# Another order of the start, a joint transpose of both h tiles, and another end of the last sequence

### Which function is being tuned?

```python
def fake_quant(v):                       # int8 grid, one scale a row
    s = max(max(abs(v), axis=-1) / 127, 1e-8)
    return clip(round(v / s), -127, 127) * s

y = x[b] @ weight[ids[b]].T
h = layernorm(y, gamma, beta)
g = gelu(fake_quant(h) @ fake_quant(w1).T + b1)
out[b] = x[b] + fake_quant(g) @ fake_quant(w3).T + b3
```

### What does the change do?

The start is reordered on all five engines, the loads included. Sequence 0's x comes in two parts with its first weights between them. All nine first prep tiles are loaded, measured, rounded and transposed earlier; sequence 1's two first weight loads and its x are issued after them, and four pieces more of sequence 1 run before the first feed-forward product. TensorE runs 28 and 12 small products on a constant before its first two transposes. In all periods both h tiles are transposed one after the other into two banks and copied by one ScalarE operation. At the end VectorE takes from GpSimd the addition of b3 to the last x, and the scaling of the last but one sequence's output from ScalarE and GpSimd; the last gammas, betas, rescales and maxima stand in another order, and the x of the last sequence is loaded earlier.

```diff
@@ sync: start
-            load_first_x()
+            load_first_x((0,))
             sp.wait_ge(ids_loaded, 16)
             load_first_unit(0)
+            load_first_x((1,))
             load_first_unit(1)
             load_rows()
             load_first_unit(2)
-            load_prep((0,))
+            load_prep((0, 1, 2, 3, 5, 4))
+            load_first_unit(3, (1,))
+            load_prep((9,))
             load_first_unit(3, (0,))
-            load_prep((1, 2, 5, 3))
+            load_prep((7, 6, 8))
+            load_unit(1, 0)
             load_x(1)
-            load_first_unit(3, (1,))
-            load_prep((7, 4, 12, 8, 6))
             load_unit(1, 1)
-            load_prep((9,))
-            load_unit(1, 0)
-            load_prep((10,))
+            load_unit(1, 2)
+            load_unit(1, 3)
...
@@ tensor: h transposes, products, warm-up
-                transpose_tile(h_r[:, t, :], f_ps[:, 0], h_transposed)
+                transpose_tile(h_r[:, t, :], f_ps[:, t], h_transposed)
...
+            def warm(count):
+                for _ in range(count):
+                    pe.matmul(a_ps[:, 0, 0:P], ident_16[:], ident_16[:], start=True, stop=True)
...
+                if j < 2:
+                    warm((28, 12)[j])
                 pe.wait_ge(first_loaded[j], 16)
...
                 piece(p, 2, 0)
                 transpose_h(p - 1, 0)
+                transpose_h(p - 1, 1)
                 piece(p, 2, 1)
                 ffn1(p - 1, 0)
                 piece(p, 3, 0)
-                transpose_h(p - 1, 1)
                 piece(p, 3, 1)
                 ffn1(p - 1, 1)
@@ tensor: start
-            prepare((3, 4, 5, 6, 7, 8))
+            prepare((4, 5, 6))
             piece(1, 0, 0)
+            prepare((7, 8))
+            piece(1, 0, 1)
+            piece(1, 1, 0)
+            piece(1, 1, 1)
             scale_row(0)
-            piece(1, 0, 1)
+            piece(1, 2, 0)
+            piece(1, 2, 1)
             transpose_h(0, 0)
+            transpose_h(0, 1)
+            piece(1, 3, 0)
             ffn1(0, 0)
...
@@ scalar
-            def take_h(f, t):
+            def take_h(f):
-                act.wait_ge(h_transposed, TT * f + t + 1)
-                act.activation(q_t[:, t], transposed(f_ps[:, 0], I16), ACT.Copy).then_inc(h_t_ready, 1)
+                act.wait_ge(h_transposed, TT * (f + 1))
+                act.activation(q_t[:].rearrange("p t c k -> p (t c k)"),
+                               f_ps[:].bitcast(I16).rearrange("p h n -> p (h n)"), ACT.Copy).then_inc(h_t_ready, 1)
...
@@ gpsimd: end
-            residual_last(0)
...
-            residual_last(1)
...
             for t in range(TT):
-                finish(f, t)
+                pool.wait_ge(last_o_scaled, KH * (t + 1))
+                pool.wait_ge(x_b3_ready, TT * f + t + 1)
+                pool.tensor_tensor(o[:, t, :], o[:, t, :], x_res[:, t, :], ALU.add).then_inc(out_ready, 1)
@@ vector: end
+                for t in range(TT):
+                    residual_last(t)
                 last_statistics(0)
-                last_h(0)
+                last_gamma(0)
+                last_beta(0)
+                scales_h(LAST, 0, TT)
                 last_statistics(1)
-                rescale1(f, 0)
-                last_h(1)
-                rescale1(f, 1, t_ps[:, 0])
+                last_gamma(1)
+                rescale1_half(f, 0, 0, f_ps, a, 0)
+                last_beta(1)
+                rescale1_half(f, 0, 1, f_ps, a, 0)
+                scales_h(LAST, 1, TT + 1)
+                for half in range(KH):
+                    rescale1_half(f, 1, half, t_ps[:, 0], a, 1)
+                rescale1_half(LAST, 0, 0, t_ps[:, 1], a_last, TT)
                 scales_g(f, 0, a[:, 0, :], 0)
-                rescale1(LAST, 0, t_ps[:, 1], a_last, TT)
+                rescale1_half(LAST, 0, 1, t_ps[:, 1], a_last, TT)
+                scales_g(f, 1, a[:, 1, :], 1)
                 rescale_and_bias_half(0)
                 rescale_and_bias_half(1)
-                scales_g(f, 1, a[:, 1, :], 1)
+                scales_g(LAST, 0, a_last[:, 0], TT)
                 max_half(0)
-                scales_g(LAST, 0, a_last[:, 0], TT)
                 max_half(1)
...
+                for t in range(TT):
+                    for half in range(KH):
+                        finish_half(t, half, (a_ps[:], t_ps[:, 0])[t])
```

More of the change, by code:

```diff
@@ L203, in adaln_ffn_kernel @@
         last_scaled = sem("last_scaled")
+        last_o_scaled = sem("last_o_scaled")
         last_out_ready = sem("last_out_ready")
@@ L291, in load_residual, with load_first_x @@
                 sp.dma_start(x_res[:], src).then_inc(x_res_loaded, 16)
-            def load_first_x():
-                for half in range(CH):
+            def load_first_x(halves):
+                for half in halves:
                     cols = half_of(half)
@@ L341, in period @@
                     load_unit(p + 2, 0)
+                else:
+                    sp.wait_ge(x_transposed, LAST)
+                    sp.dma_start(x_last, x[LAST].rearrange("(t p) d -> p t d", p=P)).then_inc(x_last_loaded, 16)
                 store(p - 1, 0)
@@ L383, in _, with store_last @@
             period(LAST - 1)
-            sp.wait_ge(x_transposed, LAST)
-            sp.dma_start(x_last, x[LAST].rearrange("(t p) d -> p t d", p=P)).then_inc(x_last_loaded, 16)
             load_residual(LAST - 1)
+            def store_last(t, half):
+                sp.wait_ge(last_out_ready, KH * t + half + 1)
+                sp.dma_start(out[LAST, t * P:(t + 1) * P, half_of(half)], o_last[:, t, half_of(half)]
+                             ).then_inc(last_stored, 16)
             store(LAST - 1, 0)
+            store_last(0, 0)
             store(LAST - 1, 1)
[L389 to L393, removed]
+            store_last(0, 1)
+            store_last(1, 0)
+            store_last(1, 1)
             for t in range(TT):
@@ L481, in _ @@
                 pool.partition_broadcast(rows[:, k], rows_1[k]).then_inc(rows_ready, 1)
-            round_prep((0, 1, 2, 3))
+            round_prep((0, 1, 2, 3, 4, 5, 6, 7, 8))
             low_x(1, 0)
-            round_prep((4, 5, 6))
             normalisers_of(0)
-            round_prep((7, 8))
+            low_x(1, 1)
             scale_and_shift(0, 0)
             scale_and_shift(0, 1)
-            low_x(1, 1)
+            low_x(2, 0)
             add_b1(0, 0)
             round_prep((9, 10, 11, 12))
+            low_x(2, 1)
+            round_prep((13, 14, 15))
             add_b1(0, 1)
-            round_prep((13, 14, 15))
+            normalisers_of(1)
             residual(0)
-            low_x(2, 0)
-            normalisers_of(1)
-            low_x(2, 1)
             scale_and_shift(1, 0)
@@ L689, in _ @@
             split_first(8)
+            take_prep((0,))
             split_first(9)
-            take_prep((0,))
-            split_x(1, 0)
[L693 to L698, removed]
+            split_w(1, 0, 0)
+            take_prep((1,))
+            split_w(1, 0, 1)
+            take_prep((2, 3))
+            copy_y(0, 1)
+            take_prep((4,))
+            split_x(1, 0)
+            take_prep((5,))
+            split_w(1, 1, 0)
+            take_prep((6,))
+            split_w(1, 1, 1)
+            split_x(1, 1)
             normalise(0, 0)
-            split_w(1, 1, 0)
-            take_prep((6, 7, 8))
+            split_w(1, 2, 0)
+            take_prep((7,))
+            split_w(1, 2, 1)
             normalise(0, 1)
-            split_x(1, 1)
+            split_w(1, 3, 0)
+            take_prep((8,))
+            split_w(1, 3, 1)
+            copy_y(1, 0)
+            round_h(0, 0)
             take_scale_row(0)
[L705 to L708, removed]
+            split_w(2, 0, 0)
             round_h(0, 1)
-            split_w(1, 2, 1)
-            take_h(0, 1)
-            split_w(1, 3, 0)
+            split_w(2, 0, 1)
+            take_h(0)
+            split_x(2, 0)
+            split_w(2, 1, 0)
+            copy_y(1, 1)
+            split_x(2, 1)
             gelu(0, 0)
[L714 to L717, removed]
+            split_w(2, 1, 1)
+            take_prep((9, 10, 11, 12, 13))
+            round_g(0, 0)
+            take_prep((14,))
             gelu(0, 1)
[L719 to L723, removed]
+            split_w(2, 2, 0)
             take_prep((15,))
-            copy_y(1, 1)
-            round_g(0, 0)
+            normalise(1, 0)
             take_scale_row(1)
-            split_x(2, 1)
-            split_w(2, 1, 1)
-            normalise(1, 0)
             round_g(0, 1)
@@ L733, in _ @@
             normalise(1, 1)
-            both(2, 2)
+            split_w(2, 2, 1)
+            split_w(2, 3, 0)
+            round_h(1, 0)
             scale_ffn2(0, 0)
-            round_h(1, 0)
-            split_w(2, 3, 0)
+            split_w(2, 3, 1)
             take_g(0, 1)
-            split_w(2, 3, 1)
             round_h(1, 1)
```

(126 more changed lines are left out.)

42 lines of the change are left out of this document (14 added, 28 removed).

### What does the profiler show before the change?

The page is one execution under the profiler, slowest core; times in us unless marked ns, Lnnn a source line. Parts: engine busy times, 40 slices in busy tenths (PEclk is TensorE's granted clock), DMA queues, the critical chain, the costliest instruction groups (busy, mean ns, idle before and its releaser), DMA issues.

```text
span 388.7 us, 5553 instructions
## 1 busy us (share of the span) xinstructions
PE 336.1 (86%) x1732; PEld 227.5 (59%) x1760; DVE 287.2 (74%) x345; ACT 230.0 (59%) x241; POOL 278.2 (72%) x170
## 2 busy tenths in 40 slices
PE   2998816898788999999999999998999999997591
PEld 2786604666565666656665666565656666853240
DVE  1388539766797987788868886888688868388635
ACT  2244519653698747774777567756874777336460
POOL 1404329648559859995999599958996899778563
PEclk9999965999899999999999999999999999999897
DMA  7999998559549799829981999099909900440014
GB/s 251 369 259 332 188 203 197 147 113 208 164 100 217 180 272 219 160 75 293 222 166 57 286 220 192 37 291 217 208 3 287 235 18 0 160 166 1 0 56 162
DMA packets 49946, 67.33 MB, mean 173 GB/s; under 512 B 3078, under 2 KB 43014, under 8 KB 49930
## 3 DMA queue, kind: packets, MB, share of 16 engines
q1 hardware_dynamic: 49930, 67.14, 70.2%
HBM read 58.74 MB, written 8.39 MB: 173 GB/s over the span
## 4 chain that ended last, share of the span: by engine, by line
POOL 38%; issue 16%; PE 8%; DVE 6%; ACT 2%; POOLq 0%; ACTq 0%
POOL x_lo L446 7%; POOL y L421 7%; POOL o L429 6%; POOL x_res L437 6%; POOL a L441 4%; POOL y L423 4%; POOL o L432 3%; PE f_ps L1069 3%; PE t_ps L1069 1%; POOL rstd L407 1%; PE a_ps L1018 1%; DVE x_t L929 1%; PE a_ps L1019 1%; PE a_ps L1020 1%; DVE y L881 1%
## 5 line engine op out<-in xcount | busy, mean ns | idle before, releaser
L1018 PE MATMUL a_ps<-w_hi,x_hi 128*128 128x512 f32 x256 | 109.6, 428 | 2.0 <-ACT y L552 1.2
L1020 PE MATMUL a_ps<-w_hi,x_lo 128*128 128x512 f32 x256 | 101.8, 398 | 0.0
L1019 PE MATMUL a_ps<-w_lo,x_hi 128*128 128x512 f32 x256 | 101.8, 398 | 0.0
L1069 PE MATMUL f_ps<-w_q,q_t 128*128 128x512 bf16 x375 | 88.8, 380 | 5.7 <-ACT q_t L586 3.1
L763 DVE STREAM_TRANSPOSE t_ps<-w_nat 128x1024 f32<-128x1024 f32 x56 | 67.5, 1239 | 20.9 <-DMA w_nat<-in_L_cond_weight 20.6
L537 ACT ACTIVATE w_hi<-t_ps 128x1024 fp32r<-128x1024 f32 x56 | 57.2, 1023 | 31.4 <-DVE t_ps L763 30.3
L769 DVE TENSOR_TENSOR w_lo<-t_ps,w_hi 128x1024 fp32r<-128x1024 f32 x56 | 66.8, 1217 | 9.5 <-ACT w_hi L537 9.3
L1069 PEld LDWEIGHTS f_ps<-w_q,q_t 128*128 128x128 bf16 x400 | 37.1, 98 | 52.4 <-ACT q_t L586 6.4
L1018 PEld LDWEIGHTS a_ps<-w_hi,x_hi 128*128 128x128 f32 x256 | 49.6, 194 | 15.9 <-ACT y L552 3.1
L1020 PEld LDWEIGHTS a_ps<-w_hi,x_lo 128*128 128x128 f32 x256 | 49.2, 192 | 11.2
L1019 PEld LDWEIGHTS a_ps<-w_lo,x_hi 128*128 128x128 f32 x256 | 49.6, 194 | 9.1
(11 more groups left out here) (143 smaller groups left out, 456.1 us busy)
## 6 DMA issues: line engine op xcount, KB each, us to landing
w_nat<-in_L_cond_weight SPq DMA_DIRECT2D x112, 256.0 KB, 6.6
x_nat<-in_x SPq DMA_DIRECT2D x28, 256.0 KB, 9.9
x_res<-in_x SPq DMA_DIRECT2D x7, 1024.0 KB, 7.0
out<-o SPq DMA_DIRECT2D x14, 512.0 KB, 2.9
w_nat<-in_L_cond_weight SPq DMA_DIRECT2D x4, 512.0 KB, 7.0
w_q<-in_L_ffn_w SPq DMA_DIRECT2D x4, 512.0 KB, 9.1
w_scale_row<-in_L_ffn_w SPq DMA_DIRECT2D x3, 512.0 KB, 13.4
o<-in_x SPq DMA_DIRECT2D x2, 512.0 KB, 4.5
```

The lines of the kernel that those rows point to most:

```text
L1018: pe.matmul(ps, hi, w_hi[:, u, c], start=begin, stop=False)
L1019: pe.matmul(ps, hi, w_lo[:, u, c], start=False, stop=False)
L1020: last = pe.matmul(ps, lo, w_hi[:, u, c], start=False, stop=end)
L1069: last = pe.matmul(ps[:, half, :], q[:, c, :], w[:, c, half_of(half)], start=c == 0, stop=c == CB - 1)
```

### How fast was the old version?

| What | Value |
|---|---|
| Median of 3 runs | 389.77 us (389.49 to 391.45) |
| Profiled execution | 390.59 us |
| Its span in the profile | 388.7 us |
| TensorE matmuls busy | 336.1 us (86%) |
| VectorE busy | 287.2 us (74%) |
| GpSimd busy | 278.2 us (72%) |
| ScalarE busy | 230.0 us (59%) |
| Read and written in DRAM | 67.33 MB, mean 173 GB/s |

### What happened to the run time?

Faster: a run takes 4.3% less time than it did.

| | Before | After |
|---|---|---|
| Median | 390.2 us (389.49 to 391.45, 4 runs) | 375.0 us (370.9 to 377.58, 4 runs) |
| Ratio, 95% interval | 1 | 0.9572 (0.9484 to 0.9661) |
| Span of the profiled execution | 388.7 us | 375.8 us |
| TensorE matmuls busy | 336.1 us (86%) | 336.3 us (90%) |
| VectorE busy | 287.2 us | 293.9 us |

The change makes the kernel 4.3% faster. Ratios leave out an execution more than 1.5% above the fastest of the same kernel, here that of 377.58 us.

The account below looks back on a forecast made before the run. The prediction took TensorE to be nearly always busy in the loop, leaving time mainly at the start and end. It summed 389.8 - 10 - 1 - 6 = 372.8 and, for caution, said 374 us, range 365 to 383.

Parts of the forecast that it names:

- the largest term: Start: the first product of sequence 1 comes earlier, worth 7 us.
- Step 1: Start: sequence 1's first load and x are transposed and split before the second load lands; 7 us for its first product.
- Step 2: Start, 100 to 120 us: four pieces of work laid ahead of the prep copies win back 3 us of 5.5 us lost.
- The cost that was named: Start, 100 to 120 us: 5.5 us lost to prep copies between pieces, of which 3 us were counted as gain.
- Step 3: Start: warm-up products and earlier first weights let the first transposes start sooner at full clock; 1 us.
- Step 4: End: beta operation, TensorE's wait for a rounded tile and the last addition improve; 2 + 3 + 1 = 6 us.
- The 2 us for the beta operation: End: the beta operation of 3.25 us shortens because the GpSimd addition beside it goes away; 2 us.
- The 3 us for the wait for a rounded g tile: End: TensorE's last 3.75 us wait shrinks because the maximum is taken before the two half rescales; 3 us.
- The 1 us for the last additions: End: the last addition, at 384.09, follows with less crowding; 1 us.
- Step 5: Loop: the joint transpose drops one wait a period, its double-length ScalarE copy covered by a piece; 0 to 1 us.

Follow-up runs that it names:

- the changed kernel's second profile: The changed kernel run once more, unchanged, as the standard beside the kernel with the earlier weight load: 373.16 us, ratio 0.9538 to the kernel before.

### Why was the prediction right in sum and wrong in parts?

The prediction was 374 us (365 to 383); measured 375.0 us. Its terms added up to 17 us of gain (11 in the start, 6 at the end), of which 1.2 us were taken off for caution. The profiles show 12.9 us, the medians 15.2 us: the start brought 6.3 us instead of 11, the end 7.4 us instead of 6, and the loop lost 0.8 us where 0 to 1 us of gain was forecast. The mechanism of the largest term is right, but that the time came out within 1 us owes something to luck.

**The main cause.** Of the 12.9 us between the two profiles, 7.4 us come from the end and 6.3 us from the start; the loop gives 0.8 us back. The start gained because VectorE now transposes and splits the first weight load of sequence 1 while the second is in flight: the first product of that sequence moved from 64.91 to 56.92 us. With that overlap taken away by one wait, and all else as changed, the product was back at 64.94 us and the kernel took 384.1 us instead of 375.0 us; its ratio to the kernel before was 0.989 instead of 0.957. With the end changed alone the kernel took 381.4 us against 388.3 us, 6.9 us less.

**Step 1: 7 us for the first product of sequence 1, 2.5 us of them from half a megabyte less in the queue.** Right: 8.0 us, by the mechanism that was named. The second load was there 2.8 us earlier (52.84 against 55.61 us), and from it to the product it took 4.1 instead of 9.3 us.

**Step 2: 3 us more from 100 to 120 us, for having four pieces of work laid ahead of the prep copies.** Wrong, and this is the largest miss. TensorE worked 14.74 us there, 14.48 us before, and between the first product of sequence 1 and the loop 1.7 us were lost instead of 3 us gained. The cost that was named did shrink: TensorE's waits for prep copies between these two marks fell from 3.6 to 0.8 us. What was left out is what the same new order does to the second products of sequence 0. Four pieces of sequence 2 had stood between their row scale, transposes and products and now run ahead of them; without them these steps wait one after another (1.16, 1.60, 1.30 and 1.13 us), the granted clock falls (0.58 from 110 to 115 us), and one of the two products takes 5.73 instead of 3.63 us. One of the two ran slow in the same way in every other profiled run with the new start: with single transposes in the loop (6.07 us), without warm-up (5.31 us), with the first load held back (5.31 us), with one weight load of the loop issued ahead of a store (5.73 us), and in the changed kernel's second profile (5.71 us). With the end changed alone, where the pieces stand as before, both took 3.63 us. That these waits make the clock fall was read off the traces, not tested by a run.

**Step 3: 1 us for warm-up products and the earlier first weights.** No gain shows: without the warm-up the kernel took 375.2 us against 375.0 us. The first product did start earlier, at 12.01 instead of 13.35 us, but at 12.03 us without the warm-up too, so that came from the new order of the first loads. The products that the warm-up speeds up end in a wait for sequence 0's last weights (3.08 us with, 0.17 us without).

**Step 4: 2 + 3 + 1 = 6 us at the end.** The sum is near the 6.9 to 7.4 us measured, its terms are not. The 2 us for the beta operation are right in size, 3.25 us before and 1.30 us now, and the wait of 2.6 us for a rounded h tile became 0.4 us. The reason given, that it ran beside a GpSimd addition that goes away, holds only in part. The addition that goes away, of b3, began at 349.43; for 2.2 of its 3.25 us the operation ran beside the addition of b1 (346.15 to 349.47), which stays and now begins only when the beta operation is over. The Trainium skill, page "SBUF — State Buffer", section "Who interferes with whom", says that a VectorE instruction with both inputs in SBUF contends with a GpSimd instruction that reads SBUF. The two lengths of this one operation agree with it. The 3 us for the wait for a rounded g tile came to 1.0 us: the 3.7 us went, and 2.7 us came back as a wait for a ScalarE copy that stands behind a gelu waiting for VectorE. The 1 us for the last additions came to 3.8 us: from the last product to the end of the span it is 4.1 us instead of 7.9 us, as by the rows GpSimd's scaling and adding no longer run beside VectorE's last sums (additions of 2.49 and 2.06 us before, 0.69 to 1.15 us after) and hold back no store; no run took these two apart. The clock was not in the sum at all. It fell after the long wait both before (0.66 from 365 to 370 us) and in the changed kernel's profile (0.60 from 361 to 364 us), but not in four other profiles with the new end; there the stretch from the h transpose of the last but one sequence to the end is 47.2 us instead of 48.9 us, and the end is worth 9.1 us instead of 7.4 us.

**Step 5: 0 to 1 us from the joint transpose, since TensorE bounds the loop.** Wrong in its premise. The wait before the second h transpose, 0.25 to 1.1 us in each period before, did go, and the period became no shorter. In every kernel with the loop's loads in their old order the period is VectorE's wait for one weight load, 1.1 to 2.1 us, plus 38.45 to 38.52 us (plus 38.6 to 38.8 us in the first one or two periods of the runs without warm-up and with the held load), whether the h tiles are transposed together or singly. With that load issued ahead of a store the period fell to 38.39 us. TensorE, busy 38.2 of 40 us, was near the bound but not the bound: the 1.8 us that it stood still are about what the moved load gave, 1.7 to 2.0 us a period (38.39 us against 40.08 to 40.43 us). The Trainium skill, page "Trainium Kernel Development and Optimization", section "Performance Expectations", calls matmul busy time a bad metric for how close a kernel is to roofline, because matmuls are pipelined. No run here measures that distance; the idle rest beside the busy time was the useful number. The loop's 0.8 us of loss in the profile after go with longer waits for that load (1.51 to 1.95 us against 1.19 to 1.77 us), not with the change of order in it.

Why this wait varies by up to 0.9 us from period to period stays open. So does what closes the loop at 38.39 us; TensorE, then busy 39.70 of 40 us, is the first candidate, and no run tested it.

### What carries over to other kernels?

To find what closes a steady loop, subtract the wait from the period on each engine: where the rest is the same number every time, that wait is the one to try, however busy another engine looks. Here the run that took it away confirmed it. In a start that waits for two loads, give each engine work on the first before the second lands; here that brought 5.2 of the 8.0 us by which the first product moved. And when work is moved forward to fill one gap, look at what it used to separate: here its old place became a chain of waits of 1.1 to 1.6 us, with a lower clock in it.

### What did the runs show of the hardware?

- TensorE's clock can fall after waits that are each short: after gaps of 1.21, 1.16 and 1.60 us, with transposes between them, the granted clock was 0.58 from 110 to 115 us and 0.74 from 115 to 120 us, though no single wait there reached 2 us.
- The same wait at the end of the kernel, 2.73 to 2.75 us after the same rows, was followed by a lower clock in three profiles (the changed kernel's two and the one without warm-up, the next eight products taking 2.31 to 3.21 us) and by a full clock in four (1.90 us). The four ended 1.3 to 1.7 us sooner after the last but one h transpose (47.2 us against 48.5 to 48.9 us).
- A VectorE operation with two inputs in SBUF took 3.25 us where a GpSimd addition ran until 349.47 us, and ended 1.08 us after it (at 350.55 us); the same operation alone took 1.30 us.
- A landing helps only as far as the engines are free to use it. With both loads there at 49.71 us, and VectorE held until then, the first product that needs them ran 15.2 us later, at 64.94 us; in the kernel before, with another order of work, it ran 9.3 us after the last landing (55.61 and 64.91 us).
- Executions of one and the same kernel differed by up to 10 us (371.01 to 380.59 us for the changed kernel in four runs, 385.68 to 394.5 us for the kernel before in seven). Profiles differ by several us at the loop's first mark (126.3 to 130.5 us in four kernels with nearly the same start and the changed kernel's repetition), so small differences have to be read from a period or a wait, not from the total.
